# The masks of a four-head graph attention made one network earlier, in two-byte numbers

**Profiler page.** How to read it: one execution, slowest core, us unless ns; L and a number is a source line. 1 busy time by engine, 2 the same in 40 slices (tenths; PEclk the granted TensorE clock), 3 DMA queues, 4 the chain that set the end, 5 groups by cost and what they waited for, 6 DMA issues and landing times. The chain is left out here.

```text
span 1164.9 us, 19476 instructions
## 1 busy us (share of the span) xinstructions
PE 925.9 (79%) x7249; PEld 700.1 (60%) x7249; DVE 829.9 (71%) x2103; ACT 600.0 (52%) x1053; POOL 64.9 (6%) x64
## 2 busy tenths in 40 slices
PE   6678877657978985766659879799979999978990
PEld 2238636657975755555545659667736666654990
DVE  6878388799885569999965879433467777756652
ACT  4513577721325345888865347453256666650560
POOL 0000001000000010000000000000000000000773
PEclk9999998879997987999989979999989999997995
DMA  1000005424001030111005300200040110013223
GB/s 31 1 0 1 1 14 175 142 85 147 2 1 38 1 111 25 51 51 51 2 1 184 125 12 1 74 1 1 1 137 27 51 51 26 1 46 137 53 52 98
DMA packets 31469, 58.53 MB, mean 50 GB/s; under 512 B 7167, under 2 KB 20974, under 8 KB 31374
## 3 DMA queue, kind: packets, MB, share of 16 engines
q1 hardware_dynamic: 28114, 52.78, 13.8%
q0 software_dynamic: 1856, 3.80, 1.4%
q10 hardware_dynamic: 1404, 0.69, 0.2%
HBM read 53.95 MB, written 3.31 MB: 49 GB/s over the span
## 5 line engine op out<-in xcount | busy, mean ns | idle before, releaser
L957 PE MATMUL psum<-ident,g_probs 128*128 128x128 f32 x605 | 87.1, 299 | 55.4 <-ACT g_probs L1047 48.9
L65 PE MATMUL psum<-x,ident 128*128 128x512 f32 x160 | 91.7, 735 | 41.5 <-PEq L59 30.1
L957 PEld LDWEIGHTS psum<-ident,g_probs 128*128 128x128 f32 x605 | 74.4, 154 | 64.9 <-ACT g_probs L1047 55.1
L494 DVE SCALAR_TENSOR_TENSOR x<-psum,comb,x 128x128 f32<-128x128 f32 x176 | 48.6, 344 | 61.6 <-PE psum L445 61.6
L1095 DVE SCALAR_TENSOR_TENSOR g_masked<-g_dst,g_neg_src,g_masked 128x1354 f32<-128x1354 f32 x55 | 89.4, 1626 | 1.1
L1089 DVE CUSTOM_DVE_ANT_0 g_masked<-g_dst,g_mask 128x1354 f32<-128x1354 f32 x55 | 85.7, 1559 | 6.1 <-ACT g_dst L1014 6.1
L65 PEld LDWEIGHTS psum<-x,ident 128*128 128x128 f32 x160 | 36.8, 238 | 87.7 <-issue 87.7
L1047 ACT ACTIVATE g_probs<-g_masked,g_neg_max 128x1354 f32<-128x1354 f32 x55 | 78.1, 1420 | 14.7 <-DVE g_masked L1095 12.3
L772 ACT ACTIVATE g_turned_probs<-psum 128x512 f32<-128x512 f32 (+2 forms) x90 | 48.4, 586 | 61.1 <-PE psum L1378 54.9
L1378 PE MATMUL psum<-ident,g_probs 128*128 128x128 f32 x484 | 71.1, 286 | 7.2 <-ACT g_turned_probs L772 6.2
L1054 ACT ACTIVATE g_turned_probs<-psum 128x1408 f32<-128x1408 f32 x55 | 73.2, 1332 | 3.2 <-PE psum L957 3.0
(11 more groups left out here) (456 smaller groups left out, 1947.4 us busy)
## 6 DMA issues: line engine op xcount, KB each, us to landing
g_adj_t<-in_adj_t SPq DMA_DIRECT2D x22, 704.0 KB, 4.1
g_links<-in_adj SPq DMA_DIRECT2D x22, 704.0 KB, 4.1
t_links<-in_adj SPq DMA_DIRECT2D x11, 704.0 KB, 6.2
f_stock<-in_f_w SPq DMA_DIRECT2D x16, 256.0 KB, 5.0
f_w1s<-in_f_w SPq DMA_DIRECT2D x8, 128.0 KB, 2.4
f_w2s<-in_f_w SPq DMA_DIRECT2D x8, 128.0 KB, 2.7
f_n_rows<-n SPq DMA_DIRECT2D x1, 704.0 KB, 9.0
x<-in_x SPq DMA_DIRECT2D x1, 640.0 KB
```

What stands on the lines that cost most here:

```text
L65: self.nc.tensor.matmul(self.ps[:, bank, :], self.ident[:], self.x[:, 0:4, :].rearrange("p t c -> p (t c)"), start=True, stop=True)
L957: mm = nc.tensor.transpose(core.ps[:, 3 * (k % 2) + j // 4, (j % 4) * P:(j % 4 + 1) * P], probs[:, k % probs_slots, j * P:(j + 1) * P], co ...
```

**Old kernel.**

| what | before |
|---|---|
| time, median of 3 | 1164.66 us (1162.79 to 1168.08) |
| profiled execution, time | 1166.69 us |
| profiled execution, span | 1164.9 us, granted clock 0.916 |
| TensorE busy | 925.9 us (79%) |
| VectorE busy | 829.9 us (71%) |
| ScalarE busy | 600.0 us (52%) |
| first network | about 351 to 414 us |
| four-head attention | about 414 to 612 us |
| second network | about 612 to 670 us |

**Task.**

```python
x = x + _L0_ffn_ref(_layernorm(x)[None], ...)[0]      # 8 experts, 2 chosen, gelu
x = x + _L1_gnn_ref(_layernorm(x), adj, W, a, gamma, beta)
x = x + _L1_ffn_ref(_layernorm(x)[None], ...)[0]
x = x + _L2_gnn_ref(_layernorm(x), adj, ...)          # one head

def _L1_gnn_ref(x, adj, W, a, gamma, beta):           # 4 heads of 32
    h = (x @ W).reshape(n, heads, head_dim)
    src = jnp.einsum('nhd,d->nh', h, a[:head_dim, 0])
    dst = jnp.einsum('nhd,d->nh', h, a[head_dim:, 0])
    e = src[:, :, None] + dst.T[None, :, :]
    e = jnp.where(e > 0, e, ALPHA * e)
    mask = adj[:, None, :] > 0
    attn = jax.nn.softmax(jnp.where(mask, e, NEG_INF), axis=-1)
    out = jnp.einsum('nhm,mhd->nhd', attn, h).reshape(n, heads * head_dim)
    return layernorm(out) * gamma + beta
```

**Change tried.** The masks of the four-head attention are made in the first network, two after each expert's additions, into a two-byte array that the one-head attention's masks overwrite later. Five of its eight experts' weights are issued after the layer norm instead of within it, ahead of the adjacency rows. A refinement step of the inverse root takes three VectorE instructions instead of four wherever it stands. Both helpers of networks with all experts end with a one-column square root on ScalarE.

```diff
+    def ready_for_roots(self, done):
+        self.nc.scalar.activation(self.root_of_one[:], self.ident[:, 0:1], ACT.Sqrt).then_inc(done, 1)
...
+def refine(chain, rstd, t1, var):
+    nc = chain.nc
+    chain.link(nc.vector.scalar_tensor_tensor(out=t1, in0=rstd, scalar=-0.5, in1=rstd, op0=ALU.mult, op1=ALU.mult))
+    chain.link(nc.vector.tensor_tensor(t1, t1, var, ALU.mult))
+    chain.link(nc.vector.scalar_tensor_tensor(out=rstd, in0=t1, scalar=1.5, in1=rstd, op0=ALU.add, op1=ALU.mult))
...
-    chain.link(nc.vector.tensor_tensor(t1, rstd, rstd, ALU.mult))
-    chain.link(nc.vector.tensor_tensor(t1, t1, var, ALU.mult))
-    chain.link(nc.vector.tensor_scalar(t1, t1, -0.5, 1.5, ALU.mult, ALU.add))
-    chain.link(nc.vector.tensor_tensor(rstd, rstd, t1, ALU.mult))
+    refine(chain, rstd, t1, var)
...
 def ffn_stage(...):
+    early = 3
+        masks = None if mask is None else LinkMasks(core, ctx, "t1", adj, mask, ALU.is_le, False)
-            for e in range(experts):
+            for e in range(early):
+                load_expert(sp, e)
...
         with nc.Block() as block:
+            @block.sync
+            def _(sp):
+                for e in range(early, experts):
+                    load_expert(sp, e)
+                for t in range(T if masks is not None else 0):
+                    masks.load(sp, t)
...
+                core.ready_for_roots(roots)          # the end of ScalarE's block
...
                         add.then_inc(y_added, 1)
+                    if masks is not None:
+                        for t in range(2 * e, min(T, 2 * e + 2)):
+                            masks.make(dve, t)
                     if 1 <= e <= 3:
                         dve.wait_ge(y_added, 3 * e + e)
                         router.add_biases(dve, e - 1)
...
-        self.nc.vector.tensor_scalar(self.mask[:, t, :], self.links[:, n, :], 0.0, MASKED, ALU.is_equal,
-                                     ALU.mult).then_inc(self.half, 1)
+        self.nc.vector.tensor_scalar(self.mask[:, t, :], self.links[:, n, :], 0.0, MASKED, self.compare,
+                                     ALU.mult).then_inc(self.half if self.own else self.made, 1)
...
-            gat_layer(core, h, 1)
+            gat_layer(core, h, 1, mask)
```

More of the change, by code:

```diff
@@ L45, in __init__ @@
         self.totals = sb("totals", [P, T])
+        self.root_of_one = sb("root_of_one", [P, 1])
         self.have_totals = False
@@ L170, in _ @@
                 chain.link(nc.vector.reciprocal(rstd[:], root[:]))
[L172 to L175, removed]
+                refine(chain, rstd[:], t1[:], var[:])
                 nc.vector.tensor_tensor(shift[:], neg_mean[:], rstd[:], ALU.mult).then_inc(rstd_ready, 1)
@@ L392, in add_biases, with ffn_stage @@
                                      ALU.add).then_inc(self.bias_added, 1)
-def ffn_stage(core, name, affine, router_inputs, experts, parts, func, w1, b1, w2, comb, feats):
+def ffn_stage(core, name, affine, router_inputs, experts, parts, func, w1, b1, w2, comb, feats, adj=None, mask=None):
     nc = core.nc
@@ L411, in ffn_stage @@
         hid = sb("hid", [P, 2, parts, NP])
-        b_in, h_made, h_kept, y_made, y_added = core.sems(
-            *[f"{name}_{s}" for s in ("b_in", "h_made", "h_kept", "y_made", "y_added")])
+        b_in, h_made, h_kept, y_made, y_added, roots = core.sems(
+            *[f"{name}_{s}" for s in ("b_in", "h_made", "h_kept", "y_made", "y_added", "roots")])
         w_in = core.sems(*[f"{name}_w_in{e}" for e in range(experts)])
+        masks = None if mask is None else LinkMasks(core, ctx, "t1", adj, mask, ALU.is_le, False)
         def load(sp):
@@ L418, in load, with load_expert @@
             sp.dma_start(b1s[:], b1).then_inc(b_in, 16)
-            for e in range(experts):
-                sp.dma_start(w1s[:, e], w1[e].rearrange("p (c k) -> p c k", k=P)).then_inc(w_in[e], 16)
-                sp.dma_start(w2s[:, e], w2[e]).then_inc(w_in[e], 16)
+            for e in range(early):
+                load_expert(sp, e)
+        def load_expert(sp, e):
+            sp.dma_start(w1s[:, e], w1[e].rearrange("p (c k) -> p c k", k=P)).then_inc(w_in[e], 16)
+            sp.dma_start(w2s[:, e], w2[e]).then_inc(w_in[e], 16)
         layernorm_stage(core, f"{name}_ln", affine, load)
         with nc.Block() as block:
+            @block.sync
[4 more added lines that the diff above has]
+                    masks.load(sp, t)
             @block.tensor
@@ L509, with __init__ @@
     BUFFERS = 6
[L511 to L516, removed]
+    def __init__(self, core, ctx, name, adj, mask, compare, own):
+        self.core, self.nc, self.adj, self.mask, self.compare, self.own = core, core.nc, adj, mask, compare, own
+        self.links = ctx.enter_context(core.nc.sbuf_tensor(f"{name}_links", [P, self.BUFFERS, NP], F32))
+        self.other = ctx.enter_context(core.nc.sbuf_tensor(f"{name}_other", [P, P], F32))
+        self.half, self.made, self.cleared = core.sems(f"{name}_half", f"{name}_made", f"{name}_cleared")
+        self.adj_in = core.sems(*[f"{name}_adj_in{i}" for i in range(self.BUFFERS)])
     def load(self, sp, t):
@@ L523, in prepare @@
     def prepare(self, dve):
-        self.nc.vector.tensor_scalar(self.other[:], self.core.ident[:], -1.0, 1.0, ALU.mult,
-                                     ALU.add).then_inc(self.cleared, 1)
+        if self.own:
+            self.nc.vector.tensor_scalar(self.other[:], self.core.ident[:], -1.0, 1.0, ALU.mult,
+                                         ALU.add).then_inc(self.cleared, 1)
     def make(self, dve, t):
@@ L529, in make @@
         dve.wait_ge(self.adj_in[n], 16 * (t // self.BUFFERS + 1))
-        self.nc.vector.tensor_scalar(self.mask[:, t, :], self.links[:, n, :], 0.0, MASKED, ALU.is_equal,
-                                     ALU.mult).then_inc(self.half, 1)
[L532 to L535, removed]
+        self.nc.vector.tensor_scalar(self.mask[:, t, :], self.links[:, n, :], 0.0, MASKED, self.compare,
+                                     ALU.mult).then_inc(self.half if self.own else self.made, 1)
+        if self.own:
+            dve.wait_ge(self.half, t + 1)
+            dve.wait_ge(self.cleared, 1)
+            block = self.mask[:, t, t * P:(t + 1) * P]
+            self.nc.vector.tensor_tensor(block, block, self.other[:], ALU.mult).then_inc(self.made, 1)
 def deep_ffn_stage(core, name, router_inputs, experts, w1, b1, w2, b2, w3, comb, feats, adj, mask):
@@ L545, in deep_ffn_stage @@
         router = Router(core, ctx, *router_inputs)
-        masks = LinkMasks(core, ctx, adj, mask)
+        masks = LinkMasks(core, ctx, "t2", adj, mask, ALU.is_equal, True)
         w1s, w2s, w3s = [sb(n, [P, experts, P]) for n in ("w1s", "w2s", "w3s")]
@@ L549, in deep_ffn_stage @@
         h1, h2 = sb("h1", [P, 2, NP]), sb("h2", [P, 2, NP])
-        loaded, h1_made, h1_kept, h2_made, h2_kept, y_made, y_added = core.sems(
-            *[f"{name}_{s}" for s in ("loaded", "h1_made", "h1_kept", "h2_made", "h2_kept", "y_made", "y_added")])
+        loaded, h1_made, h1_kept, h2_made, h2_kept, y_made, y_added, roots = core.sems(
+            *[f"{name}_{s}" for s in ("loaded", "h1_made", "h1_kept", "h2_made", "h2_kept", "y_made", "y_added", "roots")])
         loads = [(w1s, w1), (w2s, w2), (w3s, w3), (b1s, b1), (b2s, b2)]
@@ L642, in _ @@
                         router.keep(act)
+                core.ready_for_roots(roots)
             @block.vector
@@ L1134, in _ @@
                     make_mask(1)
-                else:
+                if layer == 2:
                     nc.vector.tensor_scalar(core.x[:], core.x[:], 0.5, None, ALU.add).then_inc(half_added, 1)
@@ L1800, in invert @@
         link(nc.vector.reciprocal(rstd, self.deviation[:, own]))
[L1801 to L1804, removed]
+        refine(self.chain, rstd, t1, var)
     def finish(self, dve, a, b):
@@ L2746, in program @@
             core.recycle()
[L2747 to L2751, removed]
-            gat_layer(core, h, 1)
-            core.recycle()
-        with ExitStack() as inner:
-            mask = inner.enter_context(nc.sbuf_tensor("g2_mask", [P, T, NP], mybir.dt.bfloat16))
+        with ExitStack() as inner:
+            mask = inner.enter_context(nc.sbuf_tensor("link_mask", [P, T, NP], mybir.dt.bfloat16))
+            if run("f0"):
+                router = ("r0", 8, h["f0_wr"], None, h["f0_b2"], comb, False, True, 0, core.nf)
+                ffn_stage(core, "f0", None, router, 8, 1, ACT.Gelu, h["f0_w1"], h["f0_b1"], h["f0_w2"], comb, core.nf,
+                          h["adj"], mask)
+                core.recycle()
+            if run("g1"):
+                gat_layer(core, h, 1, mask)
+                core.recycle()
             router = ("r1", 4, h["f1_wr"], h["f1_br"], h["f1_b3"], comb, True, False, 1, core.nf)
```

**Forecast.** The prediction took VectorE to bound the four-head attention, where the change acts. It summed 7.3 + 1.2 + 1.0 + 0.5 - 0.3 = 9.7 us saved, giving 1155.0 us, range 1150 to 1160.

**Outcome.** Faster: a run takes 1.0% less time than it did.

The changed kernel took 1153.4 us (median of 5 runs, 1149.61 to 1157.19) against 1164.26 us for the kernel before, measured beside it (5 runs, 1162.79 to 1168.08). The ratio is 0.9898, with a 95% interval of 0.9865 to 0.9931: about 1% faster, by 8 to 16 us, and clear of the noise.

The account below looks back on a forecast made before the run.

Parts of the forecast that it names:

- main term: Four-head attention: nine masks taken out of the stretch that VectorE bounds, 0.8 us each, 7.3 us saved.
- small terms: Last attention's norm 1.2 us, shorter refinements 1.0, fewer weight issues ahead of the first network 0.5, later experts' masks -0.3.
- Nine masks at 0.8 us: Four-head attention: masks leaving VectorE's bound stretch, counted at 0.8 us because successive instructions overlap a little; 7.3 us saved.
- The first two masks: Four-head attention: made while VectorE waits for the first products anyway, so removing them was counted as no gain.
- ScalarE was not to take over: Four-head attention: ScalarE would not become the limit, with about 12 of each tile's 14 us its own work.
- The first network was to hold the masks: First network: two masks per expert, 1.8 us, should fit VectorE's 2.57 us wait; 0.3 us allowed for later experts.
- The other side: First network: masks delay every expert, 9.8 us, and late adjacency loads cost another 10, about 1175 us; slower given 0.03.
- The early square root: Three norms lose a 1.28 us table load: hidden in the four-head attention's norm, 1.20 us counted in the last attention's.
- The shorter refinement: Inverse root in the norms: 0.2 us saved each time where exposed, about 1 us in all.
- the later weights: Ahead of the first network: fewer weight issues, 0.5 us saved.

**Why the prediction was right.**

The main cause is VectorE's time in the four-head attention. Nine masks no longer stand in a stretch in which VectorE is busy 98% of the time; the stretch fell from 140.4 to 133.1 us, and the kernel took 1153.4 instead of 1164.26 us. With the masks alone moved the kernel was 6.6 us faster; with everything but the masks 2.4 us; and with nine instructions of the same size, whose results nobody reads, put at the masks' old places the stretch was 140.3 us again. The forecast of 9.7 us less (1155) stands beside 10.9 measured (8.0 to 15.7). The mechanism of the main term was right and its size too. That the whole sum came within 1.2 us is in part luck, for the small terms are not each borne out.

- Nine masks at 0.8 us were to give 7.3 us. The stretch fell by 7.3 us. It paid to take the distance between starts (0.80 to 0.81 us) and not the duration of a row (0.89 us), which would have given 8.0. The stretch ran from the attention's fifth maximum to the reciprocal of its tenth tile.
- The first two masks were to give nothing, as VectorE waits for its first operands there. It waited 1.28 us before its first maximum, and now 2.83: the time of the masks became idle time.
- ScalarE was not to take over, though the forecast put it at about 12 us of each tile's 14; its row (102.27 of 134 us) gives 10.7. It was busy 111.5 us of the stretch before and 111.6 after, out of 133.1: about 20 us are still between it and the bound.
- The first network was to hold the masks in VectorE's waits, at a price of 0.3 us. From the first expert's output to the attention's norm it took 42.29 us before (372.04 to 414.33) and 42.38 after (366.82 to 409.20): 0.09 us for eleven masks.
- The other side, masks holding up every expert and adjacency landing late, did not come: the waits before the fourth expert's additions shrank from 2.57 to 0.96 us, and no mask waited for its rows. The room was smallest at the early experts and not, as forecast, at the later ones: no wait was left before the second expert's additions (1.67 us before), and 0.20 us before the third's.
- The early square root was to be hidden in the four-head attention's norm and to show in the last attention's. The table load is gone from the attention's norm, and its scaling starts 4.40 us after the norm's start instead of 5.83; but TensorE's side products still start when its six unread products are done. In the one-head attention's norm, which the sum passed over, it is hidden the same way: the side products start 8.14 us after the norm's start before and 8.20 after. In the last attention the first real product came 8.65 us after the norm's start instead of 9.73, 1.1 us for 1.2 forecast, although a bias's transfer now ends last (TensorE waits 1.61 us for it where it had waited 0.92). But the products from there on, twelve in TensorE's row, ran slower (6.69 us instead of 4.96, at a granted clock of 0.74 instead of 1.00), so that they were done 15.18 us after the norm's start instead of 14.53. With everything but the masks, the six unread products of this norm took 7.08 instead of 5.39 us, the first real product came at 9.2 us, and the twelve were done at 14.0; with the masks alone, which leaves the root where it was, at 14.2. So the 1.2 us are not shown. The last attention's twelve products before and after, from the timelines:

```profile
855.38 4.96 PE L1319 MATMUL psum<-nf,g_w 128*128 128x512 f32 x12 [0.92 <-PEq L150]
...
837.67 6.69 PE L1347 MATMUL psum<-nf,g_w 128*128 128x512 f32 x12 [1.61 <-DMA g_o_bias<-in_g_bo]
```

- The shorter refinement (0.2 us each time, three instructions for four) and the later weights (0.66 us less idle time before the router's products) were put at 1.0 and 0.5 us. The later weights alone measured 2.3 us (0.2 to 4.4). All the small parts together measured 2.4 us, between 0 and 4.9, for 2.7 forecast, and the kernel with nine instructions put back, which has them all, was 6.0 us faster than before (3.9 to 8.1); they can't be told apart from one another at this noise.

ScalarE's rows show what the square root's place saves on that engine: before, its table is loaded ahead of the norm's first squares; after, no load stands there. From the timeline of the four-head attention's norm before:

```profile
414.30 1.28 ACT L201 ACT_TABLE_LOAD   x1 [7.11 <-PEq L59]
415.59 0.20 ACT L201 ACTIVATE g_ln_stat<-ident 128x1 f32<-128x1 f32 x1
415.83 0.40 ACT L205 ACTIVATE g_ln_square<-x,g_ln_stat 128x128 f32<-128x128 f32 x1
```

And after:

```profile
409.18 0.20 ACT L209 ACTIVATE g_ln_stat<-ident 128x1 f32<-128x1 f32 x1 [5.68 <-PEq L60]
409.47 0.40 ACT L213 ACTIVATE g_ln_square<-x,g_ln_stat 128x128 f32<-128x128 f32 x1
```

The first square comes 1.53 us after the start of the load before, and 0.29 us after the start of the norm now: 1.24 us. The Trainium skill, in "ScalarE: Activation LUTs" under "What ACT_TABLE_LOAD costs", puts a change of table at about 1.28 us for the load and 1.38 us for a drain. The trace agrees with the first figure (1.28 us). The second isn't seen, neither here, where ScalarE had stood idle for 7.11 us, nor right behind busy rows: in the first network of the kernel before, loads start at 370.51 and 372.03 us without idle time in front, and the next rows start 1.30 us later each.

The profiles alone would have given a wrong account. They differ by 16.7 us, and 6.3 us of that lie at two heads, the first network's from its router's products to the first expert's output (10.6 to 7.3 us) and the attention's six unread products (8.4 to 5.4 us), at a granted clock of 1.00 for 0.68 and 0.63. The kernel with nine instructions put into the attention is the whole change up to that attention. Here are the router's products and the attention's six, for that kernel, for the whole change and for the kernel before:

```profile
360.52 3.41 PE L301 MATMUL psum<-r_router_w,nf 128*128 128x8 f32 x22 [0.92 <-PEq L161]
413.49 6.98 PE L66 MATMUL psum<-x,ident 128*128 128x512 f32 x12 [2.86 <-PEq L60]
...
359.54 2.59 PE L301 MATMUL psum<-r_router_w,nf 128*128 128x8 f32 x22 [0.92 <-PEq L161]
409.20 5.39 PE L66 MATMUL psum<-x,ident 128*128 128x512 f32 x12 [2.87 <-PEq L60]
...
361.45 4.01 PE L293 MATMUL psum<-r_router_w,nf 128*128 128x8 f32 x22 [1.58 <-PEq L150]
414.33 8.39 PE L65 MATMUL psum<-x,ident 128*128 128x512 f32 x12 [2.79 <-PEq L59]
```

So the same instructions up to that point ran at either clock. The first network's head took 10.6 us at 0.68 in all of the other five profiles (the kernel before and the four experiments), whatever they had of the change, so nothing ties its 3.3 us to the change. Of the attention's 3.0 us the same holds for 1.6 (6.98 against 5.39). The other 1.4 may be the change's: the six products took 8.39 and 8.44 us in the two profiles in which all eight experts' weights are issued within the first network's norm, and 6.98, 6.98, 7.01 and 5.39 in the four in which five come after it. One profile of each kernel doesn't settle that, and what decides the clock in a given run is open. The times bear out that the profile of after was a favourable one: of the changed kernel's five runs the two with a mean granted clock of 0.925 and 0.926 took 1149.97 and 1149.61 us, the other three (0.915 to 0.917) 1153.4 to 1157.19.

**What to carry to other kernels.**

Work that doesn't depend on the layer it serves (here masks of a fixed adjacency) belongs in a stage where its engine waits, and its worth is read from two places: the distance between starts in the bound stretch that it leaves, and the idle time in front of the rows that it lands between. A shortened norm gives nothing where another engine's fixed work ends last, so look at what the first real product waits for before counting an instruction saved. And where runs scatter by several us, take a stage's difference between two profiles apart by granted clock before explaining it: where the same instructions ran at another clock, look at further kernels with the same instructions up to that point before you count it as the change.

**What the runs showed of the hardware.**

TensorE's first products after a norm can take very different times for the same work: 22 router products of the first network took 4.01, 3.86, 3.47, 3.41, 3.41 and 2.59 us in the six profiles, and the 10.6 us from them to the first expert's output were granted 0.68 of the full 2.4 GHz in five of them (part of it at the lower level, 1.2 GHz), against 1.00 over 7.3 us in the one with 2.59 us. What TensorE did before was alike: some 9 us of idleness (8.8 to 9.2), the norm's six products and eleven transposes, and 0.92 us (1.48 and 1.58 in the two in which all the weights are issued within the norm) of idleness again. VectorE's masking pass reads a two-byte mask as fast as a four-byte one beside a four-byte operand (1561 ns as the median of 55 with two-byte masks, 1562 ns of 55 of which 44 had four-byte ones), and writing the one or the other takes nearly the same time (884 and 894 ns).
